# A transformer block on one core: attention output placed by transfers between SBUF tiles, and the choice and scatter of the mixture of experts rearranged

## The chip, the core and the metric

The kernel runs on one core of a Trainium2 chip. Five engines work in parallel and meet at semaphores: PE (TensorE, matrix products), DVE (VectorE), ACT (ScalarE), POOL (GpSimd) and SP (SyncE, which only issues transfers here). The metric is the time of the whole program in microseconds on the device; lower is better.

## What is computed

A transformer block over 4 x 1024 tokens of width 256: attention with 16 heads of width 16, a residual and a layer norm, then a mixture of 16 experts (the best two per token, and one shared expert), a residual and a layer norm.

```
x = layernorm(x + attention(x, w_qkv, w_proj))       # rope on q and k, softmax over 1024 keys
scores = sigmoid(x @ gate_w);  selected = top_k(scores + bias, 2)
weights = scores[selected] / sum(scores[selected])
shared = (silu(x @ shared_gate) * (x @ shared_up)) @ shared_down
routed = sum over the 2 experts e of weights[e] * ((silu(x @ g[e]) * (x @ u[e])) @ down[e])
x = layernorm(x + shared + routed)
```

## The kernel before

The program is a row of blocks. Within one, each engine has its own queue, whose order is written out by hand; between blocks all engines meet.

**Attention** (`attention`) goes through 16 units: 4 batches of 4 groups of 4 heads. A unit has 16 steps: two halves of 512 queries, each over 8 blocks of 128 keys. In step t PE makes the scores of four heads (L275), ACT takes their exponentials from PSUM (L405) and PE multiplies them with V into `acc_ps` (`values`, L308). The softmax needs each query's maximum first. So PE also makes scores 11 steps ahead with the queries on partitions (`maxima`, L290), in two groups per step in two PSUM buffers, `maxima_ps`, that only DVE's reduction frees (L454). Every eight steps `split_maxima` turns the maxima into two parts, PE transposes them (`turn_negmax`, L333), ACT copies them and SP places them as extra rows of the query stack (`place_negmax`, L233).

Some steps carry an extra: at steps 2 and 4 the projection of q and k of the unit after next (`project_qk`, L319, two matmuls of 512 columns per half), at 7, 10, 11 and 12 of a batch's last two units the projection of V of the next batch, one tile of 128 tokens each (`project_v`, L326). `extras_of` lists them and `step_table` gives each its PSUM bank. Projections of q and k are copied by ACT, swapped by SP (L212), multiplied with the rope angles by POOL (`rope`), and stacked by transfers from SP (`load_k_stack`, L225) and POOL (`load_q_stack`, L523). Eleven steps of maxima lead in before the first scores; V of batch 0 is projected in them.

At the end of a half ACT copies `acc_ps` (L412). It has four heads of 32 rows each: 16 of output, one that is the softmax's sum, as V has a column of ones there, and 15 unused. A step later PE transposes it into a maxima buffer (`turn_out`, L340), and DVE inverts the sums, which are then 16 numbers per partition (L474), and multiplies (L477, `normalise`), so that tokens lie on partitions in `attn`.

**Output projection, norm and router** (`attention_norm_router`) goes through 8 quads of 512 tokens. POOL sorts the heads of `attn` (L746), PE transposes them (L668), ACT copies them (L701), PE multiplies with `w_proj` (L659); DVE adds x, takes mean and variance, POOL the power -0.5 (L751), DVE applies both (L731); PE transposes the result (L677), ACT copies it (L704), PE makes the 16 router logits (L686), ACT the sigmoid (L707).

**Experts** (`moe`). PE and ACT run the shared expert in 8 quads, with POOL's product of gate and up between (`multiply`, L904). Beside it DVE chooses the two experts of each token (L1119 to L1130), PE counts (`count`, behind quad 2) and DVE works out the row of each token's copy in a list sorted by expert (L1133 to L1153, `slots`). Behind its eighth `multiply` POOL scatters the tokens into this list in DRAM, 64 indirect transfers of 128 rows (L933), 32 for each choice. Only when all have landed does SP load the first rows and the 80 tiles of routed experts begin.

**Combine** reads back the results, adds and norms.

Of the kernel before, what the change touches and what calls it, by code (L numbers as in the profile page):

```python
# [6 lines left out]
P = 128  # L7
# [5 lines left out]
HG = 4  # L13
# [3 lines left out]
HALF = 512  # L17
# [7 lines left out]
V_AT = [7, 10, 11, 12]  # L25
# [35 lines left out]
def extras_of(t):  # L61

    found = []
    if t >= 0:
        u, s = t // STEPS, t % STEPS
        if s in QK_AT and u + 2 < UNITS:
            found.append(("qk", u + 2, QK_AT.index(s)))
        if s in V_AT and u % GROUPS >= 2 and u // GROUPS + 1 < B:
            found.append(("v", u // GROUPS + 1, u % GROUPS % 2 * 4 + V_AT.index(s)))
    else:  # L70
        k = t + LEAD
        if k < 2:
            found.append(("qk", 1, k))
        if 1 <= k <= KT:
            found.append(("v", 0, k - 1))
# [4 lines left out]


def turned_at(t):

    return t > KT and t % KT == 1
# [7 lines left out]
def step_table():  # L92
# [7 lines left out]
    for t in range(-LEAD, ALL_STEPS + 2):  # L100
# [11 lines left out]
        if turned_at(t):  # L112
            at["out", t // KT - 1] = groups
            groups += 1
# [3 lines left out]
def attention(nc, x_t, w_units, cos_t, sin_t, eye, attn, rows_dram, spare_ids):  # L118
# [6 lines left out]
    with ExitStack() as ctx:  # L125
# [31 lines left out]
        acc_sb = sb("acc_sb", [P, HALF])  # L157
        recip = [sb(f"recip{p}", [P, 4, HG]) for p in range(2)]
# [36 lines left out]
        recip_done = sem("recip_done")  # L195
# [5 lines left out]
        PLACED = 2 * M_ROWS * 16  # L201

        @block.sync
        def _(sp):
# [22 lines left out]

            def place_negmax(w, h):
# [18 lines left out]
            for u in range(UNITS):  # L247
                w = u + 2
                if u + 1 < UNITS:
                    load_k_stack(u + 1)  # L250
                if w < UNITS:
                    swap(w, 0)
                place_negmax(u, 1)
                if w < UNITS:
                    swap(w, 1)
                    if w % GROUPS == GROUPS - 1 and w + 1 < UNITS:
                        sp.wait_ge(bank_filled, at["qk", w, 1] + 1)
                        load_x((w + 1) // GROUPS)
                if u + 1 < UNITS:
                    place_negmax(u + 1, 0)  # L260

        @block.tensor
        def _(pe):
# [33 lines left out]
            def values(t, half):  # L297
                kt, b = t % KT, t // (GROUPS * STEPS)
                g = t // STEPS % GROUPS
                if half == 0:  # L300
                    pe.wait_ge(bank_freed, at["score", t, HG - 1] + 1)
                    if t == 0:
                        pe.wait_ge(v_cleared, 4)
# [19 lines left out]
            def project_v(b, tile):  # L323
                out = bank(at["v", b, tile])
                for k in range(2):
                    last = nc.tensor.matmul(out[:, 0:D], xt_sb[:, k, tile * P:(tile + 1) * P],  # L326
                                            w_sb[:, k, :, 2 * HG * HD:3 * HG * HD], start=(k == 0), stop=(k == 1))
# [6 lines left out]

            def turn_out(half):
                n = at["out", half]
                pe.wait_ge(group_freed, n - (GROUP_RING - 1))
                pe.wait_ge(acc_copied, half + 1)
                for q in range(4):
                    last = nc.tensor.transpose(maxima_ps[n % GROUP_RING][:, q * P:(q + 1) * P], acc_sb[:, q * P:(q + 1) * P], eye_f[:, :])  # L340
                last.then_inc(group_filled, 1)
# [5 lines left out]
            for t in range(-LEAD, ALL_STEPS + 2):  # L347
# [24 lines left out]
                if turned_at(t):  # L372
                    turn_out(t // KT - 1)

        @block.scalar
        def _(act):
# [8 lines left out]
            def copy_v(b, tile):  # L385
                act.wait_ge(bank_filled, at["v", b, tile] + 1)
                if tile == 0:
                    act.wait_ge(v_cleared, 4)
                    if b >= 2:
                        act.wait_ge(pv_done, (b - 1) * GROUPS * STEPS)  # L390
                nc.scalar.copy(v_sb[b % 2][:, tile, :, 0:HD],
                               scores_ps[at["v", b, tile] % RING][:, 0:D].rearrange("p (h d) -> p h d", d=HD)).then_inc(bank_freed, 1)
# [37 lines left out]
        def _(dve):  # L430
# [39 lines left out]
            def normalise(half):  # L470
                n = at["out", half]
                dve.wait_ge(group_filled, n + 1)
                out4 = maxima_ps[n % GROUP_RING][:, 0:HALF].rearrange("p (t g c) -> p t g c", g=HG, c=VW)
                nc.vector.reciprocal(recip[half % 2][:, :, :], out4[:, :, :, HD]).then_inc(recip_done, 1)  # L474
                dve.wait_ge(recip_done, half + 1)
                dst = attn[:, half * (4 * HG * HD):(half + 1) * (4 * HG * HD)]
# [937 lines left out]
```

## Time and profile before

| | |
|---|---|
| time, median of three runs | 1257.56 us (1256.66 to 1257.87) |
| the profiled execution | 1259.91 us, its span 1258.1 us |
| attention | 0 to 832.5 us, first exponential at 68.51 |
| projection, norm, router | 832.5 to 908.3 us |
| shared expert, choice | 908.4 to 951.3 us |
| scatter | 951.45 to 1035.13 us |
| routed experts, combine | to the end |
| PE, DVE, ACT, POOL busy | 83%, 68%, 58%, 39% of the span |

The profile is of one execution. A start is in us from the span's beginning. "Idle before" is the time in which an engine had nothing to do ahead of an instruction, with the one that ended it. A busy PE isn't PE at its peak, as matmuls are pipelined. PEclk is the granted clock as a share of 2.4 GHz; 0.5 is 1.2 GHz. It was at the lower level from 46.15 to 83.70 us and at the upper one from there to 834.63; then at the lower one from 834.63 to 844.87, from 896.07 to 913.14 and from 957.51 to 1046.26.

### The profile page before, as it was taken

The numbers are of one execution on the slowest core, as the hardware profiler recorded it, in microseconds if no ns is written. First come the engines' busy times: TensorE is split into PE (matmuls) and PEld (weight loads), VectorE is DVE, ScalarE is ACT, GpSimd is POOL, SyncE is SP. The second block draws the span as 40 slices with busy tenths as digits, with TensorE's granted clock in tenths as the row PEclk, the third lists the DMA queues.
The fourth block names the chain that finished last, engine by engine and source line by source line (L and its number), as shares of the span: only waits on it lengthen the run. The fifth ranks groups of instructions, "written<-read, shape, count | busy, mean of one in ns | idle before, by whom it ended". The sixth has DMA issues, their size and how long they took to land. (4 is left out here: it accounts for less than half of the span.)

```text
span 1258.1 us, 21693 instructions
## 1 busy us (share of the span) xinstructions
PE 1039.5 (83%) x7794; PEld 511.5 (41%) x7795; DVE 850.0 (68%) x1173; ACT 725.6 (58%) x1435; POOL 489.0 (39%) x592
## 2 busy tenths in 40 slices
PE   1999999999999999999999999979892008999600
PEld 0433334443334343334343333348751007777500
DVE  3669888889888889887888899417382004445355
ACT  0148777778777778777777788833241002333235
POOL 5523342433532523533433440003126764555544
PEclk7669999999999999999999999989797558999955
DMA  5222331231430331430321331028102224444266
GB/s 145 42 35 61 94 61 50 70 60 37 113 65 31 69 74 39 102 82 31 69 64 49 65 80 42 2 62 280 29 4 71 96 101 139 151 138 149 93 197 203
DMA packets 66203, 105.21 MB, mean 84 GB/s; under 512 B 11840, under 2 KB 48064, under 8 KB 66112
## 3 DMA queue, kind: packets, MB, share of 16 engines
q1 hardware_dynamic: 50752, 61.94, 18.6%
q0 software_dynamic: 15360, 42.04, 11.8%
q8 instruction: 59, 0.97, 0.3%
q14 instruction: 32, 0.26, 0.1%
HBM read 36.76 MB, written 33.63 MB: 56 GB/s over the span
## 5 line engine op out<-in xcount | busy, mean ns | idle before, releaser
L454 DVE TENSOR_REDUCE negmax<-maxima_ps 128x1 f32<-128x1024 f32 x512 | 624.9, 1224 | 122.7 <-PE maxima_ps L290 119.4
L405 ACT ACTIVATE probs<-scores_ps 128x512 f32<-128x512 f32 x1024 | 557.2, 597 | 100.6 <-PE scores_ps L275 57.7
L290 PE MATMUL maxima_ps<-k_st,q_st 48*128 48x512 f32 x1024 | 374.5, 455 | 22.3 <-DMA k_st<-part 18.6
L275 PE MATMUL scores_ps<-q_st,k_st 50*128 50x512 f32 x1024 | 376.6, 447 | 0.0
L308 PE MATMUL acc_ps<-probs,v_sb 128*32 128x256 f32 x4096 | 328.7, 393 | 9.0 <-ACT acc_sb L412 8.6
L275 PEld LDWEIGHTS scores_ps<-q_st,k_st 50*128 50x128 f32 x1024 | 156.5, 186 | 203.3 <-ACT probs L405 158.8
L523 POOL DMA_DIRECT2D q_st<-part x192 | 96.0, 508 | 237.7 <-PE scores_ps L275 224.7
L290 PEld LDWEIGHTS maxima_ps<-k_st,q_st 48*128 48x128 f32 x1024 | 153.9, 189 | 33.9 <-issue 22.0
L308 PEld LDWEIGHTS acc_ps<-probs,v_sb 128*32 128x32 f32 x4096 | 81.7, 108 | 195.7 <-issue 115.6
L1059 ACT ACTIVATE gate<-bank 128x128 f32<-128x128 f32 x80 | 22.2, 277 | 150.1 <-PE bank L1002 150.1
L993 PE MATMUL bank<-idn,rows 128*128 128x128 f32 x160 | 31.4, 279 | 87.7 <-DMA rows<-rows_dram 87.4
L918 POOL DMA_INDIRECT out_dram<-x_t,result_row x80 | 77.1, 964 | 65.6 <-issue 30.9
L1101 DVE COPY rows_t<-bank 128x256 f32<-128x256 f32 x80 | 34.0, 424 | 93.8 <-PE bank L993 93.5
L1002 PE MATMUL bank<-weights,rows_t 128*128 x320 | 84.6, 388 | 1.2 <-issue 1.2
L503 POOL TENSOR_TENSOR term_s<-swapped,sin_sb 128x512 f32<-128x512 f32 x30 | 38.5, 1282 | 108.1 <-DMA swapped<-raw 108.1
L501 POOL TENSOR_TENSOR term_c<-raw,cos_sb 128x512 f32<-128x512 f32 x30 | 38.4, 1280 | 103.1 <-ACT raw L383 103.1
L319 PE MATMUL scores_ps<-xt_sb,w_sb 128*128 128x512 f32 x128 | 68.1, 659 | 8.1 <-DMA w_sb<-in_w_units 8.1
L933 POOL DMA_INDIRECT rows_dram<-x,slots x64 | 62.5, 977 | 19.3 <-issue 19.1
L383 ACT COPY raw<-scores_ps 128x512 f32<-128x512 f32 x32 | 18.7, 586 | 83.7 <-PE scores_ps L319 83.7
L1107 DVE TENSOR_TENSOR hidden<-bank,gate 128x128 f32<-128x128 f32 x80 | 23.3, 292 | 64.2 <-ACT gate L1059 64.2
L993 PEld LDWEIGHTS bank<-idn,rows 128*128 128x128 f32 x160 | 22.7, 144 | 96.7 <-issue 89.1
L1002 PEld LDWEIGHTS bank<-weights,rows_t 128*128 128x128 f32 x320 | 55.5, 194 | 6.9 <-issue 2.3
(125 smaller groups left out, 947.7 us busy)
## 6 DMA issues: line engine op xcount, KB each, us to landing
q_st<-part POOLq DMA_DIRECT2D x192, 64.0 KB, 4.5
rows_dram<-blank POOLq DMA_DIRECT2D x16, 642.5 KB, 3.6
rows<-rows_dram SPq DMA_DIRECT2D x20, 514.0 KB, 3.8
k_st<-part SPq DMA_DIRECT2D x64, 128.0 KB, 5.1
routed<-out_dram SPq DMA_DIRECT2D x16, 512.0 KB, 6.1
swapped<-raw SPq DMA_DIRECT2D x60, 128.0 KB, 2.0
xt_sb<-in_x_t SPq DMA_DIRECT2D x4, 1024.0 KB, 5.0
k_st<-part SPq DMA_DIRECT2D x64, 64.0 KB, 5.2
```

The source lines that it names most:

```text
L275: nc.tensor.matmul(out[:, :], k_st[w % 2][base:base + ROWS + M_ROWS, n % 2, s % KT * P:(s % KT + 1) * P].bitcast(F32R), q_st[w % 2][base:b ...
L290: mm = nc.tensor.matmul(maxima_ps[n % GROUP_RING][:, kh * HALF:(kh + 1) * HALF], q_st[w % 2][base:base + ROWS, qt // 4, j % 2, qt % 4 * P: ...
L308: last = nc.tensor.matmul(acc_ps[j * VW:(j + 1) * VW, cols], v_sb[b % 2][:, kt, g * HG + j, :], probs[t % PROBS][:, j, cols], start=(kt == ...
L319: last = nc.tensor.matmul(out[:, 0:HALF], w_sb[:, k, w % GROUPS, 0:2 * HG * HD], xt_sb[:, k, c * HALF:(c + 1) * HALF], start=(k == 0), sto ...
L405: nc.scalar.activation(probs[t % PROBS][:, n, :], scores_ps[at["score", t, n] % RING][:, :], ACT.Exp, scale=SCALE).then_inc(bank_freed, 1)
L454: nc.vector.tensor_reduce(negmax[m // KT][:, group_head(m, i), m // 2 % 4:m // 2 % 4 + 1], maxima_ps[n % GROUP_RING][:, :], AX.X, ALU.max, ...
L503: nc.gpsimd.tensor_tensor(term_s[:, :], swapped[:, cols], sin_sb[:, cols], ALU.mult).then_inc(terms_done, 1)
L523: pool.dma_start(q_st[w % 2][stack_rows, :, pair, :], part[j * HD:(j + 1) * HD, n // 2, :].rearrange("d (a t) -> d a t", a=2)).then_inc(q_ ...
L918: nc.gpsimd.indirect_dma_start(out_dram, bass.IndirectOffsetOnAxis(result_row[par][:, t:t + 1], 0), result[par][:, t, :], None).then_inc(d ...
L933: nc.gpsimd.indirect_dma_start(rows_dram, bass.IndirectOffsetOnAxis(slots[:, k * TILES + t:k * TILES + t + 1], 0), x1[:, t, :], None).then ...
L993: last = nc.tensor.transpose(rows_t_ps[k % 2][:, c * P:(c + 1) * P], rows[q][:, k % QUAD, c * P:(c + 1) * P], idn[:, :])
L1002: last = nc.tensor.matmul(gate_up_ps[n][:, 0:2 * F], rows_t[n][:, c * P:(c + 1) * P], weights[:, bass.ds(at + c * 2 * F, 2 * F)], start=(c ...
```

## The change

Attention. `turn_out` and DVE's `normalise` go. V's columns 16 to 31 are all ones, so the accumulator has the sum in 16 rows for each head, beside 16 rows of output. ACT copies it into one of two tiles, and SP places its parts by eight transfers: outputs to `attn_t`, with channels on partitions, and sums to `sums[c]` (`place_out`). When a pair of units is complete, DVE inverts its sums two units later in four pieces of 128x256, at steps 2 and 4 (`invert`), and POOL multiplies (`normalise`). V is projected two tiles at a time, at steps 7 and 11. The last pair is finished in the next block.

Norm and router. No sorting, transposing and copying of the attention output; two projection buffers; ACT applies the norm; loops written out. DVE chooses the experts here, in three parts. The constants of the choice are loaded here.

Experts. `count` comes first. POOL does two of its eight products before the scatter and the others between scatters of the first choice. The row buffers lie in `x1_t`.

```diff
-V_AT = [7, 10, 11, 12]
+V_AT = [7, 11]
...
+            def place_out(half):
+                u, h = half // 2, half % 2
+                b, c = u // GROUPS, u // 2 % 2
+                cols = slice(h * HALF, (h + 1) * HALF)
+                sp.wait_ge(acc_copied, half + 1)
+                if u >= 4:
+                    sp.wait_ge(normalised, (u // 2 - 2) * 2 + h + 1)
+                for j in range(HG):
+                    to = (u % 2 * HG + j) * HD
+                    sp.dma_start(attn_t[to:to + HD, b, c, cols], acc_sb[h][j * VW:j * VW + HD, :]).then_inc(moved[h], 16)
+                    sp.dma_start(sums[c][to:to + HD, cols], acc_sb[h][j * VW + HD:(j + 1) * VW, :]).then_inc(moved[h], 16)
...
                 if u + 1 < UNITS:
                     load_k_stack(u + 1)
+                if u > 0:
+                    place_out(2 * u - 1)
                 if w < UNITS:
                     swap(w, 0)
                 place_negmax(u, 1)
...
+                place_out(2 * u)
                 if u + 1 < UNITS:
                     place_negmax(u + 1, 0)
...
             def copy_acc(half):
                 act.wait_ge(pv_done, (half + 1) * KT)
-                if half > 0:
-                    act.wait_ge(group_filled, at["out", half - 1] + 1)
-                nc.scalar.copy(acc_sb[:, :], acc_ps[:, :]).then_inc(acc_copied, 1)
+                if half >= 2:
+                    act.wait_ge(moved[half % 2], half // 2 * MOVED)
+                nc.scalar.copy(acc_sb[half % 2][:, :], acc_ps[:, :]).then_inc(acc_copied, 1)
...
+            def invert(pair, h, part):
+                width = HALF // 2
+                cols = slice(h * HALF + part * width, h * HALF + (part + 1) * width)
+                if part == 0:
+                    dve.wait_ge(moved[h], (2 * pair + 2) * MOVED)
+                nc.vector.reciprocal(sums[pair % 2][:, cols], sums[pair % 2][:, cols]).then_inc(inverted, 1)
...
+                if t >= 2 * STEPS and t % STEPS in QK_AT:
+                    invert(t // (2 * STEPS) - 1, t // STEPS % 2, QK_AT.index(t % STEPS))
...
+            def normalise(pair):
+                b, c = pair // 2, pair % 2
+                for h in range(2):
+                    cols = slice(h * HALF, (h + 1) * HALF)
+                    pool.wait_ge(inverted, (pair * 2 + h + 1) * 2)
+                    nc.gpsimd.tensor_tensor(attn_t[:, b, c, cols], attn_t[:, b, c, cols], sums[c][:, cols], ALU.mult)\
+                        .then_inc(normalised, 1)
...
             for p in range(2):
-                nc.gpsimd.memset(v_sb[p][:, :, :, :], 0.0).then_inc(v_cleared, 1)
+                nc.gpsimd.memset(v_sb[p][:, :, :, HD:VW], 1.0).then_inc(v_cleared, 1)
...
                     load_q_stack(u + 1)
+                if u >= 3 and u % 2 == 1:
+                    normalise((u - 3) // 2)
```

In the block of norm and router: SP's first transfers, ahead of those of `wp_sb`, `idn`, `wg_sb` and `x_q`; PE's order (`project` waits for the sum of the quad before last, the last two also for POOL's products, `turn` for ACT's `apply`); `apply`; and DVE's order, in which `normalise(g)` is sum, `bn_stats`, `bn_aggr`, variance plus eps, a wait for POOL's power and the shift, and `choose` the 13 operations of L1119 to L1130 for a part of the quads:

```diff
+            for j in range(HG):
+                to = (HG + j) * HD
+                sp.dma_start(attn_t[to:to + HD, B - 1, 1, HALF:L], acc_sb[1][j * VW:j * VW + HD, :]).then_inc(last_moved, 16)
+                sp.dma_start(sums[1][to:to + HD, HALF:L], acc_sb[1][j * VW + HD:(j + 1) * VW, :]).then_inc(last_moved, 16)
...
+            for g in range(QUADS + 3):
+                if g < QUADS:
+                    project(g)
+                if 2 <= g < QUADS + 2:
+                    turn(g - 2)
+                if g >= 3:
+                    route_logits(g - 3)
...
+                for t in range(QUAD):
+                    last = nc.scalar.activation(x1[:, g * QUAD + t, 0:D], summed[g % 2][:, t, :], ACT.Identity,
+                                                bias=shift[g % 2][:, t:t + 1], scale=rstd[g % 2][:, t:t + 1])
...
+            nc.vector.reciprocal(sums[1][:, 0:HALF], sums[1][:, 0:HALF]).then_inc(inverted, 1)
+            for g in range(QUADS):
+                normalise(g)
+                if g == 1:
+                    dve.wait_ge(last_moved, 2 * HG * 16)
+                    nc.vector.reciprocal(sums[1][:, HALF:L], sums[1][:, HALF:L]).then_inc(inverted, 1)
+                if g == 6:
+                    choose(0, 4, 0)
+            choose(4, 2, 1)
+            choose(6, 2, 2)
```

In the experts' block:

```diff
             place_ids(0)
-            for q in range(QUADS):
+            for q in range(2):
                 multiply(q)
             pool.wait_ge(slots_set, 1)
...
                 for t in range(TILES):
+                    if k == 0 and t % 4 == 0 and 2 <= t // 4 + 1 < QUADS:
+                        multiply(t // 4 + 1)
                     nc.gpsimd.indirect_dma_start(rows_dram, bass.IndirectOffsetOnAxis(slots[:, k * TILES + t:k * TILES + t + 1], 0),
...
+            count()
             for q in range(QUADS + 1):
...
-                if q == 2:
-                    count()
```

## Rows read from the trace of the kernel before

**Rows 1.** Windows: busy us (and instructions) of each engine, PE's clock, DMA, GB/s.
```profile
400.00:600.00 200.00, 197.78 (x1705) 78.74 (x1697) 170.72 (x167) 156.36 (x301) 72.71 (x96) 1.00 0.27 62
...
832.50:908.30 75.80, 65.38 (x384) 58.98 (x384) 39.89 (x112) 18.87 (x25) 16.17 (x17) 0.85 0.47 149
...
908.40:951.30 42.90, 42.56 (x122) 23.85 (x122) 34.55 (x50) 18.63 (x31) 12.31 (x9) 0.94 0.05 12
951.30:1035.20 83.90, 1.99 (x8) 1.44 (x8) 2.45 (x2) 1.48 (x3) 62.79 (x65) 0.54 0.28 99
```

**Rows 2.** Timeline of DVE in unit 9 (starts, us, idle before).
```profile
516.72 4.92 DVE L454 TENSOR_REDUCE negmax<-maxima_ps 128x1 f32<-128x1024 f32 x4 [1.92 <-PE maxima_ps L290]
...
523.56 2.46 DVE L454 TENSOR_REDUCE negmax<-maxima_ps 128x1 f32<-128x1024 f32 x2 [1.39 <-PE maxima_ps L290]
526.28 8.60 DVE L454 TENSOR_REDUCE negmax<-maxima_ps 128x1 f32<-128x1024 f32 x7 [0.26 <-PE maxima_ps L290]
```

**Rows 3.** Timeline of ACT in units 9 and 10.
```profile
516.51 4.72 ACT L405 ACTIVATE probs<-scores_ps 128x512 f32<-128x512 f32 x8
...
523.35 2.26 ACT L405 ACTIVATE probs<-scores_ps 128x512 f32<-128x512 f32 x4
...
533.13 0.59 ACT L412 COPY acc_sb<-acc_ps 128x512 f32<-128x512 f32 x1
533.60 1.12 ACT L405 ACTIVATE probs<-scores_ps 128x512 f32<-128x512 f32 x2
534.97 1.09 ACT L405 ACTIVATE probs<-scores_ps 128x512 f32<-128x512 f32 x2 [0.25 <-PE scores_ps L275]
536.79 1.09 ACT L405 ACTIVATE probs<-scores_ps 128x512 f32<-128x512 f32 x2 [0.73 <-PE scores_ps L275]
538.28 8.46 ACT L405 ACTIVATE probs<-scores_ps 128x512 f32<-128x512 f32 x14 [0.40 <-PE scores_ps L275]
...
554.27 0.59 ACT L412 COPY acc_sb<-acc_ps 128x512 f32<-128x512 f32 x1
...
587.75 2.32 ACT L405 ACTIVATE probs<-scores_ps 128x512 f32<-128x512 f32 x4
...
591.28 2.31 ACT L405 ACTIVATE probs<-scores_ps 128x512 f32<-128x512 f32 x4
```

**Rows 4.** Groups by line on DVE: busy us, mean ns of one, idle before.
```profile
L477 DVE TENSOR_TENSOR attn<-maxima_ps,recip 128x256 f32<-128x256 f32 x25 | 10.6, 425 | 0.9
...
L474 DVE RECIPROCAL recip<-maxima_ps 128x16 f32<-128x16 f32 x25 | 6.2, 247 | 0.0
...
L1167 DVE RECIPROCAL score_sum<-score_sum 128x32 f32<-128x32 f32 x1 | 0.4, 354 | 0.0
```

**Rows 5.** One line on SP's queue: shortest, median, longest ns of an issue.
```profile
L225 SPq DMA_DIRECT2D k_st<-part x64: 584/679/2087, 20.1 to 749.1; - x64
```

**Rows 6.** Timeline of PE in the lead-in: four matmuls of one V tile.
```profile
54.13 2.07 PE L326 MATMUL scores_ps<-w_sb,xt_sb 128*128 128x256 f32 x4
```

**Rows 7.** Timeline of PE, norm and router: a projection, a quad's logits.
```profile
875.26 3.70 PE L659 MATMUL proj_ps<-wp_sb,attn_t 128*128 128x256 f32 x16
...
900.45 3.43 PE L686 MATMUL logits_ps<-wg_sb,x_t 128*128 128x16 f32 x16
```

**Rows 8.** One line on ACT, in the combine.
```profile
L1251 ACT ACTIVATE scaled<-summed,shift_g,rstd_g x32: 583/585/601, 1217.5 to 1254.1; 128x256 f32<-128x256 f32 x32
```

**Rows 9.** Timeline, experts' block: DVE's first count, slots, an addition; a scatter.
```profile
925.22 0.69 DVE L1133 COPY totals<-bank 128x512 f32<-128x512 f32 x1 [1.42 <-PE bank L971]
...
933.94 0.20 DVE L1153 CAST slots<-score 128x64 uint32<-128x64 f32 x1
...
953.98 1.23 DVE L1174 TENSOR_TENSOR attn<-attn,x 128x1024 f32<-128x1024 f32 x1 [1.11 <-ACT attn L1050]
954.17 1.88 POOL L933 DMA_INDIRECT rows_dram<-x,slots  x1 [0.30 <-issue]
```

**Rows 10.** Groups by line on POOL, experts' block.
```profile
L904 POOL TENSOR_TENSOR shared_t<-gate_t,up_t 128x512 f32<-128x512 f32 x8 | 12.1, 1508 | 25.9 <-ACT up_t L1045 25.9
```

More of the change, by code:

```diff
@@ L484, in _ @@
                 first_rope(h)
[L485 removed]
+            for t in range(-LEAD, ALL_STEPS):
                 r = t + LEAD
@@ L691, in _, with project @@
-            pe.wait_ge(small, 3 * 16)
-            in_turn(pe, QUADS, 2, 3, quad, QUADS // 2)
+            def project(g):
+                if g >= 2:
+                    pe.wait_ge(summed_done, g - 1)
+                if g >= QUADS - 2:
+                    pe.wait_ge(normalised, g - (QUADS - 2) + 1)
+                for t in range(QUAD):
+                    for c in range(2):
+                        last = nc.tensor.matmul(proj_ps[g % 2][:, t * D:(t + 1) * D],
+                                                attn_t[:, g // 2, c, g % 2 * HALF + t * P:g % 2 * HALF + (t + 1) * P],
+                                                wp_sb[:, c, :], start=(c == 0), stop=(c == 1))
+                last.then_inc(proj_ready, 1)
@@ new lines, in score @@
+            def score(g):
+                act.wait_ge(logits_ready, g + 1)
+                nc.scalar.activation(router[:, g * (QUAD * EXPERTS):(g + 1) * (QUAD * EXPERTS)], logits_ps[:, :],
+                                     ACT.Sigmoid).then_inc(router_done, 1)
+            for g in range(QUADS + 3):
+                if g < QUADS:
+                    apply(g)
+                if 2 <= g < QUADS + 2:
+                    copy_turned(g - 2)
+                if g >= 3:
+                    score(g - 3)
@@ L729, in quad @@
                 dve.wait_ge(rstd_done, g + 1)
[L730 to L735 removed]
+                nc.vector.scalar_tensor_tensor(shift[g % 2][:, :], meanvar[:, :, 0], -1.0, rstd[g % 2][:, :],
+                                               ALU.mult, ALU.mult).then_inc(shift_done, 1)
@@ new lines, in _, with __init__ @@
+            normalise(0)
+            for g in range(QUADS):
+                pool.wait_ge(var_done, g + 1)
+                if g >= 2:
+                    pool.wait_ge(x1_done, g - 1)
+                nc.gpsimd.tensor_tensor(rstd[g % 2][:, :], var_eps[:, :], half_power[:, :], ALU.pow).then_inc(rstd_done, 1)
+                if g == 2:
+                    normalise(1)
+class Choice:
+    def __init__(self, sb):
+        self.idn = sb("idn", [P, P])
+        self.before_sb = sb("before_sb", [P, P])
+        self.restart = sb("restart", [P, EXPERTS, TILES])
+        self.tile_no = sb("tile_no", [P, ROUTED_TILES])
+        self.result_id = sb("result_id", [P, 2 * TILES], U32)
+        self.chosen = sb("chosen", [P, 2, TILES, EXPERTS])
+        self.both_b = sb("both_b", [P, TILES, EXPERTS], BF16)
@@ L764, in moe @@
+def moe(nc, x1, x1_t, total, router, choice, weights, gains, rows_dram, out_dram):
     SLOT = 16
```

339 lines of the change are left out of this document (144 added, 195 removed).

## The prediction

> **What bounds it now.** I read the busy shares, then windows by stage [rows 1]. In attention (200 us of it shown) PE is full and DVE and ACT near it. In output projection, norm and router (832.5 to 908.3) PE leads, 65 of 76 us. In the shared expert's stage (908.4 to 951.3) PE is full. Then comes the scatter, 84 us in which only POOL works.
>
> In attention I went to ACT's and DVE's timelines. The reader is to see the beat: seven maxima of DVE in a row take 8.60 us, 1.23 each, and a step has two of them and four exponentials, so a plain step is 2.46 us [rows 2]. DVE has nothing to spare in it. It is idle only where PE does something else: 1.92 us beside the first projection block, 1.39 beside the second, where `split_maxima` comes too [rows 2].
>
> **Attention: what goes.** Behind an accumulator copy, pairs of exponentials start at 533.60, 534.97, 536.79, 538.28: 1.37, 1.82, 1.49 us apart, where 1.23 is plain [rows 3]. The 0.14 in the first is the copy's, which stays. The 0.59 in the second is `turn_out`'s four transposes; the 0.26 in the third is DVE's `normalise` (0.247 + 0.425 [rows 4]) holding a maxima buffer. So 0.85 us per half goes. The loop has 31, the last without maxima: 30 x 0.85 + 0.59 = **26.1 us**. Behind the last copy the block ends without transposes, reciprocal and product: 0.6 + 0.7 = **1.3 us**.
>
> V blocks: a one-tile block makes a step 3.53 (587.75 to 591.28), 1.07 more. A block of twice the work, as the new ones are, is the qk block: 516.51 to 523.35 are two steps, 6.84, so 4.4 for its own, 1.97 more [rows 3]. Two for four in six units: 6 x (4.28 - 3.94) = **2 us**.
>
> **Attention: what comes.** A reciprocal of 128x256 isn't in the trace. It has 0.247 for 16 elements, 0.354 for 32, and a simple product of 256 at 0.425 [rows 4], of which 0.16 is fixed if an element takes a cycle's 1.04 ns. The slope is 0.107/16 = 6.7 ns: 0.354 + 224 x 0.0067 = 1.85 us. Lower bound, with 0.16 fixed and (0.354 - 0.16)/32 = 6.1 ns: 1.7. Upper bound, nothing fixed: 8 x 0.354 = 2.8, which the slope makes unlikely beyond 2.2. I take 1.85, the one drawn through both rows.
>
> The Trainium skill, "VectorE: DVE Perf Modes", on why the pipe has eight slices, says reciprocal iterates a divide with a repeat count of 8. Were that eight cycles an element at the page's 0.96 GHz, 32 elements would be 0.27 and with the fixed part 0.43, where the row has 0.354; by the page the estimate for 256 is 2.3 us, and the rival (a) below would be the forecast. The row speaks against it.
>
> Beside the first block 1.85 + 0.05 fits the 1.92. Beside the second the split comes too (1.9 + 0.45 against 1.97): DVE is 0.4 late. In the plain beat a maxima buffer is free about 0.4 us before PE wants it, and the step behind has 0.2 us more for the negmax transpose: nearly free, **0.5 us** in all. At 2.2 us DVE is 1.1 late, PE stalls 0.45 per unit, some 6.5 us in all.
>
> Units 14 and 15 project nothing, yet `invert` runs there. Unit 14 would be two halves of 21.14 (533.13 to 554.27 [rows 3]) less 2 x 0.85 = 40.6 us. DVE has 32 x 1.23 + 2 x 0.45 + 2 x 1.9 = 44.1: 3.5 more, less 0.4 that the buffers absorb. In unit 15 one piece falls among the last ten maxima: 1.4. **Cost 4.5 us.**
>
> The transfers: SP issues between tiles cost 0.68 (median) [rows 5], 5.4 for the eight of a half. Behind `place_out(2u-1)` stand `swap(w, 0)`, `place_negmax(u, 1)`, `swap(w, 1)`. Stacks and outputs end 11 us into a unit, so `swap` comes 1.4 us later; the negmax of step 8 is ready only at 19 us. Behind `place_out(2u)`, issued by 32 us, stands the negmax of step 13, ready at 40. `copy_acc` now waits for transfers issued nearly a unit earlier; behind it stand all exponentials, but it never waits. POOL's `normalise` (2 x 1.28 us) waits for DVE's second piece at step 4; rope behind it starts 8 us later and ends about 32 us into a unit of 44 to 48, when the next stacks want it. All hidden; without the cover each us late would be PE's.
>
> Lead-in: V comes in four double blocks at k = 1 to 4 for eight single ones. DVE's beat there is about 3.25 us. A single block at half clock, 2.07 [rows 6], with 1.3 of maxima, just hides; a double one, 4.1 + 1.3, lies 2.1 over. Two of the four meet full clock (some 1.2 in all), one or two half. **3.5 us lost**; from 5 gained (the clock stays up with denser work) to 6 lost (it returns later).
>
> Attention: 26.1 + 1.3 + 2 - 0.5 - 4.5 - 3.5 = **21 us gained**.
>
> **Norm and router.** Times from the stage's start. Eight transfers (5 us) go ahead of wp, idn and wg, so PE starts at 8.4, not 3.6. Sixteen projection matmuls take 3.70 at full clock [rows 7], 6.5 at half, where the first come: quads 0 and 1 done at 15 and 19.5. Then PE's 3.70 + 1.04 + 1.86 rule, about 6.1 a quad overlapped, without the attention transposes' 0.9, and DVE's 4.5 (sum to rstd 4.3, shift 0.2), its 128x512 reciprocal (3.6) behind quad 1, and ACT's application, 4 x 0.585 = 2.3 by the combine's form [rows 8]. Quad g's projection waits for the sum of quad g-2, its turning for ACT's application, 6.8 behind DVE's start on it; DVE starts on quads 0 to 3 at 15, 19.5, 28 (the reciprocal between), 32.5. So quads 2 to 7 are projected at 23, 27.5, 33.5, 41 (quad 2's turning waits until 35), 47, 53. DVE puts `choose(0, 4)` ahead of quad 7: 13 operations of 256 elements, 0.425 + 0.035 each: 6.0, from 51.5. Quad 7 is normed at 62, applied at 64.5, then turned and routed: 16 router matmuls take 3.43 at the half clock that this tail has today [rows 7], half that at full. So 69 or 74, and the last `choose`, 13 x 0.33 = 4.3, ends at 73.5 to 78. Today 75.8. I take 77: **1 us lost**.
>
> **Scatter.** Today the first scatter is 43 us into the last expert stage, behind the eighth `multiply`, though the slots are there at 934.14 [rows 9]. Now the choice is done, the count goes first, and its chain to the slots is 8.9 us (925.22 to 934.14 [rows 9]): 10.6. Two multiplies are done at 12. First scatter at **12.6**, 30.4 earlier. Its 84 us take in six multiplies of 1.5 + 0.1 [rows 10]: 9.6. Expert quads come every 5.2 us (PE's 43 us for eight), the stream wants one every 6.7: no wait. But DVE's later work now lies beside it. A scatter issue of 1.88 instead of 0.96 stands beside an addition of DVE's [rows 9, 10]; the three scatters beside 2.5 us of DVE lost 1.1, 0.44 for one. DVE's two-input work there is 8 x 1.23 + 3 = 13 us: 5.7. Bounds: 0, if it falls into gaps, and 13. Gain 30.4 - 9.6 - 5.7 - 0.7 (its chain beside the first multiplies) = **14.4 us**. Tiles and combine stay.
>
> The Trainium skill, "SBUF — State Buffer", on the engine ports, has DVE and GpSimd take their shared pair for a whole instruction, the loser fully blocked. By that the loss would be the upper bound and the gain 7; the 1.88 agrees in kind, the three together don't in size.
>
> **Sum.** 21 - 1 + 14.4 = 34.4. The profiled execution took 1259.91 (span 1258.1), the median is 1257.56, 2.35 less; no term hangs on the difference. 1257.6 - 34.4 = **1223 us**.
>
> **Rivals.**
> (a) DVE bounds attention: a reciprocal of 2.2 to 2.3, or rope's operations holding some. For: DVE's 44.1 per unit is within 0.4 of PE's 44.4. Against: the slope. 1223 + 7 to 15 = 1230 to 1238.
> (b) The other side: every piece at 2.2 and held by one POOL operation of 1.28. 40.3 + 2 x 3.5 = 47.3 per unit against 44.4, 14 units: 40 more, 1258 to 1265. It decides from 3.3 us a piece. Against: a single-source operation.
> (c) Full exclusion in the scatter, or the expert's ring (ACT's gates wait for `multiply`) holds it: 7 to 14 us less gained, 1230 to 1237.
> (d) The lead-in keeps full clock and the contention is small: 1209 to 1215.
> (e) The transfers aren't hidden: a negmax lands late. Each us per half costs 30; the margins of 6 us speak against it.
>
> **Chances.** Forecast (1215 to 1230) 0.55, (a) 0.14, (c) 0.10, (d) 0.14, (b) 0.04, (e) 0.03. The range 1208 to 1239 holds the forecast, (a), (c) and (d), less their tails. A measurement here tells 0.2%, 2.5 us. Faster 0.94, same 0.01, slower 0.05.
>
> **What would show it.** Units of 44.4 and 48.4 us, not 46.1 and 50.4; no idle of 0.73 and 0.40 behind the accumulator copy; reciprocal at 1.85; PE waiting for DVE in units 14 and 15; first exponential at 72, not 68.5; norm stage 77; first scatter 12.6 into its stage. It is wrong if the reciprocal is over 2.3, the clock in the lead-in differs, or the stream stretches by more than 13 us.

## The result and the profile after

The changed kernel took 1254.26 us (median; 1242.27 to 1265.05) against 1258.34 for the kernel before (1256.20 to 1261.80): a ratio of 0.993, with an interval of 0.990 to 0.995. Run again later (a2 below) it gave 1240.99 against 1258.6, 0.989 (0.984 to 0.994). The ratios compare the executions as a set, without the two above 1262 us; the medians alone give 0.997 and 0.986. So it is faster, by 4 and by 18 us in the two series, and not by the 34 that were forecast; both times lie above the forecast's range, which ended at 1239.

The times of one program fall into groups: near 1242 us at a mean granted clock of 0.90, near 1255 at 0.887, near 1264 at 0.881. I show the profiled execution of a2 (1240.11 us, span 1238.3), and that of the first series (1265.05, span 1263.2) where the two differ.

Span by span, kernel before against a2:

| stretch | before | a2 | gained | forecast |
|---|---|---|---|---|
| start to the norm stage | 832.56 | 808.15 | 24.4 | 21 |
| norm, router, choice | 75.83 | 101.58 | −25.8 | −1 |
| to the last scatter issue | 126.75 | 106.33 | 20.4 | 14.4 |
| rest | 222.97 | 222.23 | 0.8 | 0 |
| sum | 1258.1 | 1238.3 | 19.8 | 34.4 |

Two of the three parts gained more than forecast. The third, norm, router and choice, lost 25 us that the forecast didn't have. In the 1265.05 execution the four are 1.0, −25.7, 18.2 and 1.3: there the attention lost 23 us of its gain besides.

**Attention.** Windows of a2. The first stands beside that of [rows 1]: DVE went from 171 to 186 busy us in 200, PE is full still. The second is the norm stage's: PE works 63 of 102 us there.

```profile
400.00:600.00 200.00, 197.51 (x1719) 76.64 (x1715) 185.58 (x165) 159.83 (x304) 81.98 (x108) 1.00 0.38 82
808.10:909.70 101.60, 63.21 (x320) 57.10 (x320) 46.22 (x129) 26.64 (x49) 10.68 (x11) 0.73 0.38 118
```

ACT behind an accumulator copy (timeline of a2). In [rows 3] the pairs there came 1.37, 1.82 and 1.49 us apart; the idle times of 0.73 and 0.40 are gone, and six exponentials run at the plain beat.

```profile
492.83 0.59 ACT L413 COPY acc_sb<-acc_ps 128x512 f32<-128x512 f32 x1
493.30 1.12 ACT L406 ACTIVATE probs<-scores_ps 128x512 f32<-128x512 f32 x2
494.68 3.55 ACT L406 ACTIVATE probs<-scores_ps 128x512 f32<-128x512 f32 x6 [0.26 <-PE scores_ps L286]
```

DVE beside the two projection blocks (timeline of a2), then its group of pieces. The gaps of 1.92 and 1.39 [rows 2] now hold a piece each; beside the second, split and piece are done before PE has to wait for a maxima buffer. Units take 44.43 and, with V blocks, 48.28 us (46.12 and 50.38 before).

```profile
498.55 1.74 DVE L476 RECIPROCAL sums<-sums 128x256 f32<-128x256 f32 x1
500.55 4.92 DVE L455 TENSOR_REDUCE negmax<-maxima_ps 128x1 f32<-128x1024 f32 x4 [0.26 <-PE maxima_ps L301]
505.51 0.17 DVE L466 CAST negmax_parts<-negmax 128x16 fp32r<-128x16 f32 x1
505.71 0.17 DVE L468 TENSOR_TENSOR negmax_parts<-negmax,negmax_parts 128x16 f32<-128x16 f32 x1
505.81 1.74 DVE L476 RECIPROCAL sums<-sums 128x256 f32<-128x256 f32 x1
507.47 2.38 DVE L455 TENSOR_REDUCE negmax<-maxima_ps 128x1 f32<-128x1024 f32 x2
...
L476 DVE RECIPROCAL sums<-sums 128x256 f32<-128x256 f32 x22 | 38.4, 1743 | 0.0
```

**Units 14 and 15**, where nothing is projected. PE in unit 14, first in the 1265.05 execution:

```profile
730.37 0.49 PE L301 MATMUL maxima_ps<-k_st,q_st 48*128 48x512 f32 x1 [0.63 <-DVE negmax L455]
...
736.91 0.49 PE L301 MATMUL maxima_ps<-k_st,q_st 48*128 48x512 f32 x1 [0.86 <-DVE negmax L455]
...
737.25 0.58 PE L301 MATMUL maxima_ps<-k_st,q_st 48*128 48x512 f32 x1
737.76 1.08 PE L319 MATMUL acc_ps<-probs,v_sb 128*32 128x256 f32 x8
```

and in a2:

```profile
731.46 0.49 PE L301 MATMUL maxima_ps<-k_st,q_st 48*128 48x512 f32 x1 [0.63 <-DVE negmax L455]
...
738.00 0.49 PE L301 MATMUL maxima_ps<-k_st,q_st 48*128 48x512 f32 x1 [0.86 <-DVE negmax L455]
```

The waits are the same to 10 ns: a piece of 1.74 us stands where no projection covers it. In the first execution the granted clock falls right behind the second (1.08 us for eight value matmuls instead of 0.64). It comes back at 764.6, and is at half again from 798.7 to the attention's end. In that execution units 14 and 15 take 54.5 and 54.2 us to the last exponential, in a2 43.1 and 42.1. I call the slow one a slow tail. Its second fall comes 2.8 us behind a wait of another kind: at 795.98 PE has waited 0.96 us for a negmax of unit 15. In a2 this wait is 0.68 us, at 785.38, and no fall follows.

The windows of unit 14, first in that execution and then in a2, say it in one column, PEclk:

```profile
720.00:774.00 54.00, 52.23 (x386) 18.11 (x378) 41.78 (x38) 35.98 (x68) 7.21 (x14) 0.75 0.25 52
```

```profile
720.70:763.70 43.00, 40.96 (x388) 15.35 (x386) 42.01 (x39) 36.16 (x68) 7.58 (x15) 1.00 0.33 66
```

**Norm and router.** PE in a2, its idle time in brackets (quads 0 to 2 are one row; the rest of the loop, where it waits 1.5 us twice, is left out):

```profile
818.36 13.14 PE L677 MATMUL proj_ps<-wp_sb,attn 128*128 128x256 f32 x48 [11.43 <-DMA wg_sb<-in_gate_w]
831.34 1.04 PE L688 MATMUL x_t_ps<-idn,x 128*128 128x128 f32 x8
832.21 3.62 PE L677 MATMUL proj_ps<-wp_sb,attn 128*128 128x256 f32 x16
845.20 1.94 PE L688 MATMUL x_t_ps<-idn,x 128*128 128x128 f32 x8 [9.37 <-ACT x_t L723]
...
872.22 3.70 PE L677 MATMUL proj_ps<-wp_sb,attn 128*128 128x256 f32 x16
...
890.83 1.94 PE L688 MATMUL x_t_ps<-idn,x 128*128 128x128 f32 x8 [10.65 <-ACT x_t L723]
```

ACT's timeline beside it:

```profile
833.49 2.08 ACT L717 ACTIVATE x<-summed,shift,rstd 128x256 f32<-128x256 f32 x4 [2.27 <-DVE shift L772]
842.09 2.08 ACT L717 ACTIVATE x<-summed,shift,rstd 128x256 f32<-128x256 f32 x4 [6.52 <-DVE shift L772]
844.07 0.98 ACT L723 COPY x_t<-x_t_ps 128x1024 f32<-128x1024 f32 x1
...
887.71 2.08 ACT L717 ACTIVATE x<-summed,shift,rstd 128x256 f32<-128x256 f32 x4 [10.32 <-DVE shift L772]
889.69 0.99 ACT L723 COPY x_t<-x_t_ps 128x1024 f32<-128x1024 f32 x1
```

Quad 0 is turned by 832.4, and ACT is idle for 6.52 us from 835.6. Yet the copy of quad 0 runs at 844.07, since `apply(2)` stands ahead of `copy_turned(0)` in ACT's program, and `apply(2)` waits for DVE's shift of quad 2. PE's next turning has one buffer and waits for the copy, and the projections behind it wait too. At the end it is worse: `copy_turned(5)` stands behind `apply(7)`, `apply(7)` waits for quad 7's norm, and DVE does `choose(0, 4)` before that:

```profile
877.42 0.43 DVE L784 TENSOR_TENSOR biased<-router,bias_sb 128x256 f32<-128x256 f32 x1 [3.15 <-ACT router L727]
...
882.91 0.43 DVE L794 TENSOR_TENSOR both_b<-chosen 128x256 bf16<-128x256 f32 x1
883.26 1.22 DVE L759 TENSOR_TENSOR summed<-proj_ps,x_q 128x1024 f32<-128x1024 f32 x1
```

The group view of the stage adds it up, 23 us before the turnings:

```profile
L688 PE MATMUL x_t_ps<-idn,x 128*128 128x128 f32 x64 | 11.1, 330 | 23.0 <-ACT x_t L723 23.0
```

**Scatter.** POOL's timeline in a2 around one `multiply`, and its groups:

```profile
935.91 0.96 POOL L998 DMA_INDIRECT rows_dram<-x,slots  x1 [0.30 <-issue]
936.89 1.27 POOL L968 TENSOR_TENSOR shared_t<-gate_t,up_t 128x512 f32<-128x512 f32 x1
938.33 1.01 POOL L998 DMA_INDIRECT rows_dram<-x,slots  x1 [0.17 <-issue]
...
L998 POOL DMA_INDIRECT rows_dram<-x,slots x64 | 63.9, 999 | 18.5 <-issue 17.9 <-PE bank L1027 0.3 <-POOL x L960 0.3
L968 POOL TENSOR_TENSOR shared_t<-gate_t,up_t 128x512 f32<-128x512 f32 x8 | 11.9, 1490 | 9.9 <-ACT up_t L1107 9.7
```

The first issue comes 14.2 us into the experts' stage (43.1 before), and the last ends 92.1 later (83.7 before). A `multiply` puts the next issue 2.42 us behind the last instead of 1.26, so it costs 1.2.

An issue takes 0.96 us, and more when it starts beside an instruction of DVE with two inputs in SBUF. In [rows 9] the addition ends at 955.21 and the issue at 956.05, 0.84 behind it. In the 1265.05 execution an issue starts 0.04 us after an addition and ends 0.83 behind its end (timelines of DVE and POOL):

```profile
976.82 1.23 DVE L1222 TENSOR_TENSOR attn<-attn,x 128x1024 f32<-128x1024 f32 x1 [4.83 <-ACT attn L1112]
976.86 2.02 POOL L998 DMA_INDIRECT rows_dram<-x,slots  x1 [0.30 <-issue]
```

So how much is lost depends on how many issues happen to start beside one: the 64 issues take 63.9 us in a2 and 67.6 in that execution, where 64 x 0.96 is 61.4.

### The profile page after: what moved, and what is told of

It reads as the page before. It is cut to its first block and busy times, and to the rows that moved or that the text cites. A ratio compares the mean times of both kernels' runs of the same rounds, so it can differ in the third digit from the quotient of the medians.

```text
span 1263.2 us, 21495 instructions
## 1 busy us (share of the span) xinstructions
PE 1034.1 (82%) x7601; PEld 497.6 (39%) x7603; DVE 869.7 (69%) x1141; ACT 730.6 (58%) x1443; POOL 501.1 (40%) x598
## 5 line engine op out<-in xcount | busy, mean ns | idle before, releaser
L301 PE MATMUL maxima_ps<-k_st,q_st 48*128 48x512 f32 x1024 | 381.2, 459 | 27.0 <-DMA k_st<-part 17.8
L286 PE MATMUL scores_ps<-q_st,k_st 50*128 50x512 f32 x1024 | 389.2, 460 | 1.0 <-DMA q_st<-negmax_t 1.0
L319 PE MATMUL acc_ps<-probs,v_sb 128*32 128x256 f32 x4096 | 341.2, 406 | 8.0 <-ACT acc_sb L413 8.0
L286 PEld LDWEIGHTS scores_ps<-q_st,k_st 50*128 50x128 f32 x1024 | 159.7, 192 | 222.4 <-ACT probs L406 181.2
L1057 PE MATMUL bank<-idn,x_t 128*128 128x128 f32 x160 | 31.4, 279 | 55.0 <-DMA x_t<-rows_dram 54.8
L998 POOL DMA_INDIRECT rows_dram<-x,slots x64 | 67.6, 1056 | 18.7 <-issue 17.8
L529 POOL TENSOR_TENSOR attn<-attn,sums 128x512 f32<-128x512 f32 x14 | 18.0, 1286 | 123.6 <-DVE sums L476 123.5
```

What stands on the lines that cost most here:

```text
L286: nc.tensor.matmul(out[:, :], k_st[w % 2][base:base + ROWS + M_ROWS, n % 2, s % KT * P:(s % KT + 1) * P].bitcast(F32R), q_st[w % 2][base:b ...
L301: mm = nc.tensor.matmul(maxima_ps[n % GROUP_RING][:, kh * HALF:(kh + 1) * HALF], q_st[w % 2][base:base + ROWS, qt // 4, j % 2, qt % 4 * P: ...
L319: last = nc.tensor.matmul(acc_ps[j * VW:(j + 1) * VW, cols], v_sb[b % 2][:, kt, g * HG + j, :], probs[t % PROBS][:, j, cols], start=(kt == ...
L998: nc.gpsimd.indirect_dma_start(rows_dram, bass.IndirectOffsetOnAxis(slots[:, k * TILES + t:k * TILES + t + 1], 0), x1[:, t, :], None).then ...
```

## The experiments

Each kernel is the changed one with the edit shown, unless said otherwise. Times are medians, and the ratios are to the kernel before on the same chip, which took 1259.2 us for the first four, 1258.6 for the next four and 1259.65 for the last three.

**e1_act_order.** ACT's loop of the norm stage:

```
-                if g < QUADS:
-                    apply(g)
                 if 2 <= g < QUADS + 2:
                     copy_turned(g - 2)
                 if g >= 3:
                     score(g - 3)
+                if g < QUADS:
+                    apply(g)
```

> One edit to the changed kernel: in the norm block ACT's queue has copy_turned(g-2) and score(g-3) ahead of apply(g) instead of behind it. Theory A (the stage is long because a copy that is ready stands behind apply(g), which waits for DVE's quad g, so that two quads take one loop through project, DVE, apply, copy, turn, logits): the stage falls from 101.5 us to 75 to 80, PE's wait for x_t's copy (23 us) is gone, quads come 6.1 to 6.5 us apart at full clock. Rival B (it is long because it starts at the lower clock and starts late): at most 5 us less, quads stay 7 us apart. Whole program: A some 22 us less than the changed kernel, B under 5. The attention part stays as it is in both.

Measured 1223.86 us (1222.76 to 1231.85), ratio 0.974 (0.970 to 0.978). The stage takes 84.9 us instead of 101.6. PE's waits for the copy shrink from 9.37 and 10.65 to 0.78, 2.30 and 6.49 (timeline of PE, e1):

```profile
834.79 1.06 PE L688 MATMUL x_t_ps<-idn,x 128*128 128x128 f32 x8 [0.78 <-ACT x_t L723]
...
843.40 1.06 PE L688 MATMUL x_t_ps<-idn,x 128*128 128x128 f32 x8 [2.30 <-ACT x_t L723]
844.93 2.87 PE L698 MATMUL logits_ps<-wg_sb,x_t 128*128 128x16 f32 x16 [0.47 <-ACT router L727]
847.64 6.11 PE L677 MATMUL proj_ps<-wp_sb,attn 128*128 128x256 f32 x16
...
877.65 1.94 PE L688 MATMUL x_t_ps<-idn,x 128*128 128x128 f32 x8 [6.49 <-ACT x_t L723]
```

Two lines moved in one queue are worth 17 us: theory A, and the largest part of the missing gain. It is less than theory A's 22, as the stage stays above its 75 to 80 and PE's wait is shorter but not gone.

**e2_late_invert.** The last pair's four pieces run behind the last maxima instead of beside units 14 and 15:

```
-                if t >= 2 * STEPS and t % STEPS in QK_AT:
+                if 2 * STEPS <= t < (UNITS - 2) * STEPS and t % STEPS in QK_AT:
...
+                if t == ALL_STEPS - LEAD:
+                    for h in range(2):
+                        for piece in range(2):
+                            invert(UNITS // 2 - 2, h, piece)
```

> One edit: the four reciprocals of the seventh pair leave steps 2 and 4 of units 14 and 15 and run in one go when DVE's last maxima are done (unit 15, step 5). Theory C (the clock falls at 737 us because DVE's reciprocals leave PE idle for 0.6 and 0.9 us in unit 14, where no projection block covers them): PE stays at the upper level to the end of maxima at least, units 14 and 15 take 40.6 and some 41.5 us, attention ends at about 802 instead of 831. Rival D (the clock falls because these units have less work for PE now that the transposes are gone): the four reciprocals' 5 us at most are gained, and the clock still falls in unit 14 or 15, attention ends at 815 to 826. The norm stage stays at about 100.

Measured 1236.34 us (1233.81 to 1238.54), 0.982 (0.980 to 0.985). Unit 14 takes 40.6 us, and attention ends at 803.3, as theory C says. PE has as little work here as in the changed kernel, and its clock stays up, which speaks against rival D. All four executions have a clock of 0.902 to 0.904, none a slow tail.

**e3_filler.** The pieces stay; PE issues the scores of every odd step of units 14 and 15 twice, into the same bank.

> One edit: in units 14 and 15 each of the four score matmuls of an odd step is issued twice into the same bank (same values), so PE has more to do there; the reciprocals stay where they are. It adds up to 16 x 0.85 us of PE work, part of it on the path. Theory C: the stalls are still there, so the clock falls in unit 14 as before and attention ends at 831 or later. Rival D: the clock stays up, each step is 2.5 to 3.3 us instead of 4.32, attention ends at 810 to 818. Norm stage as before, about 100.

Measured 1249.23 us (1247.99 to 1249.59), 0.992 (0.990 to 0.994). The clock stays up in all four executions (0.904 to 0.905), and the work costs more than an undisturbed tail: 95.2 us for the two units against 85.3 (windows of e3's units 14 and 15). It doesn't decide between C and D, as it was meant to: with the longer steps PE no longer waits for DVE at all, busy 47.90 of 47.90 us, so the stalls that theory C needs are gone too.

```profile
720.30:768.20 47.90, 47.90 (x420) 21.15 (x418) 42.32 (x39) 35.98 (x68) 7.59 (x15) 1.00 0.29 60
768.20:815.50 47.30, 47.16 (x379) 20.68 (x381) 15.76 (x15) 35.76 (x67) 2.00 (x3) 1.00 0.09 27
```

**e4_order_late.** The edits of e1 and e2 together.

> Both edits, ACT's order and the late reciprocals. A and C: 75 to 80 us for the norm stage and attention's end at 802, whole program about 1210 to 1215. If B and D hold: over 1235.

Measured 1220.10 us (1217.42 to 1222.82), 0.970 (0.968 to 0.972); stage 85.2. The two gains add up without a remainder that can be told. The expected 1210 to 1215 was missed by what the stage is above 75 to 80.

**a2_after_again.** No edit.

> The changed kernel once more, nothing edited. Its twelve runs so far fell into groups: four at 1242.3 to 1243.9 us (granted clock 0.899 to 0.901), six at 1253.8 to 1256.7 (0.885 to 0.888), two at 1262.6 and 1265.1 (0.880, 0.882). Theory T (the clock falls in units 14 and 15, when PE waits for DVE there): the runs fall in the same groups, and the profiled one shows it: near 1243 us with units 14 and 15 of 43 and 41 us and no half clock in them, near 1255 with one half-clock stretch there, near 1264 with two. Rival U (the groups come from elsewhere, the lead-in or the experts): the profiled run has the half clock in unit 14 whatever its time.

Measured 1240.11, 1240.91, 1241.08 and 1253.13 us (clock 0.902 to 0.903, once 0.889). The profiled one, near 1242, has no half clock in units 14 and 15, as theory T says, and the norm stage of 101.6 all the same. With the first series and e1 that makes 20 executions with the pieces uncovered, of which 10 were slower, by 8 to 14 us or by some 21, at a lower mean clock. Only the one at 1265.05 was seen to fall in units 14 and 15; for the nine others it is inferred from time and clock, as no execution near 1254 was profiled. In the seven kernels with the pieces moved (e2, e4 to e9) there are 28 executions and none such. Eight of the ten are in the first series; without it the count is 2 of 8 against 0 of 28, so the link is likely and not proven.

**e5_order_late_small.** e4, with the eight transfers of the last half issued by SP behind the x load of quad 1, not ahead of wp, idn and wg.

> The fourth experiment's kernel (1220.1 us, norm stage 85.2) with the last half's eight transfers issued behind the second x quad instead of ahead of wp, idn and wg. Theory S (the late start is paid in full): PE starts 4.5 us into the norm stage, not 9.8, the stage takes 80 us and the kernel 1215. Rival R (the first projections at half clock and the second reciprocal, which now gets its sums 6 us later, use the time up): stage 84 to 85, kernel 1219 to 1221.

Measured 1214.73 us (1213.40 to 1215.81), 0.965 (0.964 to 0.967). PE starts 4.4 us into the stage, which takes 79.3: theory S, paid in full.

**e6_choose_last** (the "seventh kernel" of later expectations; its own calls e5 the fifth). e5 and

```
-                if g == 6:
+                if g == 7:
                     choose(0, 4, 0)
```

> The same with choose(0, 4), 6.0 us of DVE, behind the norm of quad 7 instead of ahead of it. Theory S (it delays quad 7's sum, and so the last turning, logits and choice): beside quad 7's application, turning and logits, some 9 us, it is hidden, the stage is 4.5 us shorter than with the fifth kernel (75 to 76) and the kernel 1210. Rival R (DVE isn't the last link, ACT and PE are): no difference to the fifth kernel. Third way: the two choices behind it queue up and the stage is 1 to 2 us longer.

Measured 1209.50 us (1206.82 to 1211.48), 0.961 (0.960 to 0.963): the fastest kernel that computes the whole block. The stage takes 75.9 us, 3.4 less than in e5: theory S, a little below its 4.5. PE's longest wait before one of the last turnings is 2.44 us (timeline of e6), where it was 10.65 in a2.

```profile
862.61 1.94 PE L692 MATMUL x_t_ps<-idn,x 128*128 128x128 f32 x8 [2.44 <-ACT x_t L727]
```

**b1_double_v.** The kernel before, with V projected in blocks of two tiles as in the changed one, and nothing else of the change.

> The kernel before with one part of the change alone: the V projection in blocks of two tiles (four in the lead-in, two in each of six later units). As the prediction had it: 2.0 us gained in the units, 3.5 lost in the lead-in, where the first exponential comes at 72 instead of 68.5, so 1259 + 1.5 = 1260.5. Rival L (a double block in the lead-in is hidden, since the clock comes back as early or earlier): first exponential at 67.8 to 68.5, 2 us gained in the units, 1256.5.

Measured 1256.73 us (ten executions, 1251.63 to 1263.99) against 1258.6: 0.998 (0.997 to 1.000), about 2 us and at the edge of what can be told. Units with V take 49.98 instead of 50.38 us, 2.4 in six. The first exponential comes at 68.6, as before (68.5): nothing was lost in the lead-in, rival L. The same stretch of the lead-in, first in the kernel before and then in b1, shows why:

```profile
46.20:55.80 9.60, 9.60 (x23) 5.35 (x23) 6.70 (x6) 0.74 (x2) 9.08 (x14) 0.50 0.29 46
```

```profile
46.20:55.80 9.60, 7.04 (x28) 4.15 (x28) 7.81 (x7) 1.17 (x2) 9.08 (x14) 1.00 0.29 40
```

With the denser blocks the clock stays full to 55.9 us, where it fell at 46.2, and PE does 28 matmuls in 7 us instead of 23 in 9.6. In the eleven other traces with the double blocks this stretch has a mean clock of 0.87 to 1.00. Every kernel with the double blocks has its first exponential at 67.8 to 69.0.

**e7_small_totals.** e6, and in DVE's additions `total[:, of_quad, 0:4]` and `x1[:, of_quad, 0:4]` for the full tiles. It leaves most of the shared expert out of the result.

> The seventh kernel (e6, 1209.5 us; first to last scatter issue 91.7 us) with DVE's eight additions to the shared total cut from 1024 elements to four of each tile (the shared expert's sum is left incomplete). The prediction's contention term: 13 us of two-input work of DVE at 0.44 each, 5.7 us of scatter time, would go: 86 us and a kernel of 1204 to 1205. Rival N (DVE's additions fall beside POOL's own gaps, or cost the issues nothing): at most 1.5 us shorter, 1208 to 1210.

Measured 1208.49 us (1208.13 to 1208.62), 0.960 (0.958 to 0.961). The stream takes 90.9 us instead of 91.7, but the two don't start alike: the first issue comes 12.8 us into the stage here and 14.15 in e6, before any addition has run. In e1, e2, e4 and e5, where it comes at 12.7 to 12.8, the stream takes 93.0 to 93.2. From the stage's start to the last issue's end it is 103.7 here, 105.8 in e6 and 105.8 to 106.3 in seven other traces that have the additions (108.5 in the 1265.05 execution). So these cost 2.1 us: less than half of the forecast's 5.7 for all of DVE's two-input work, and a little more than rival N's 1.5 for the scatter; the whole time lies in rival N's range. The issues still are 1.5 us over 64 x 0.96 (62.9), by DVE's other work.

**e8_one_piece.** e6, each half's sums inverted in one instruction beside the first block (`cols` spans the half, `part == 1` does nothing, POOL's wait halves).

> The seventh kernel with each half's sums inverted in one piece of 512 beside the first projection block, instead of 256 beside each. The piece takes 3.35 us, the block's gap is 1.92, so DVE is 1.4 late, and by the prediction 0.4 of it is absorbed: 1.0 of PE's time a unit, plain units of 45.4 instead of 44.4, 12 us over units 2 to 13, less what the second block then has free (0.4 of the split): kernel 1217 to 1222. Rival F (the rings absorb a late piece, as they did with the split): units stay at 44.4 and the kernel at 1209 to 1211.

Measured 1219.02 us (1216.78 to 1223.42), 0.969 (0.967 to 0.971): 9.5 slower than e6, as expected, so rival F is out. Plain units take 45.25, V units 49.10, each 0.8 longer. The late reciprocal (timeline of DVE, e8) delays four maxima, and the 1.33 us free beside the second block come too late to help.

```profile
501.95 3.34 DVE L476 RECIPROCAL sums<-sums 128x512 f32<-128x512 f32 x1
505.21 4.55 DVE L455 TENSOR_REDUCE negmax<-maxima_ps 128x1 f32<-128x1024 f32 x4
...
511.61 1.22 DVE L455 TENSOR_REDUCE negmax<-maxima_ps 128x1 f32<-128x1024 f32 x1 [1.33 <-PE maxima_ps L301]
```

**e9_multiplies_first.** e6, with `for q in range(QUADS): multiply(q)` ahead of the scatters, as before the change.

> The seventh kernel with all eight multiply(q) ahead of the first scatter, as in the kernel before, all else as changed. By the prediction's terms for this part alone the first scatter comes 43 us into the stage instead of 14, the six multiplies (9.6 us by the prediction, 8.7 by the trace of after) leave the stream again: 20 us slower, 1229 to 1230. Rival O (the order matters less, since the tiles behind the scatter wait for something else, such as the shared expert's down projection): under 10 us slower.

Measured 1231.58 us (1230.98 to 1233.10), 0.978 (0.977 to 0.980): 22.1 slower than e6. Against the kernel before, each on its chip, that is 21. The first scatter comes 43.9 us into the stage, and the stream takes 83.7 again. Rival O is out.

## Why the prediction was wrong

**The halves' gain, 26.1 + 1.3: right.** Units are 44.43 and 48.28 us where 44.4 and 48.4 were said. The block's end shrank from 3.59 us behind the last exponential to 2.34, 1.25.

**The reciprocal, 1.85: right, a little high.** 1.743 for 256 elements and 3.34 to 3.35 for 512 give 6.3 ns an element, between the forecast's two slopes of 6.1 and 6.7. Rival (a) needed 2.2. The estimate made from the Trainium skill, "VectorE: DVE Perf Modes" (why the pipe has eight slices), 2.3 us, doesn't agree with the measured 1.743. That DVE had so little left was right too: e8 puts 1.4 us of lateness on the first block and it costs 0.8 a unit; the forecast's way of counting said 1.0.

**V blocks, 2: right** (2.4 in b1). The 1.97 of a double block should have been 1.92 by its own rows (6.84 less two plain steps), and the term 2.6.

**Units 14 and 15, 4.5: right in size, and it missed what can follow the wait.** Unit 14 was to be 43.7 us; it is 43.07, and 40.6 without the pieces (e2); with unit 15, 41.0 against 39.2, the cost is 4.3. But in ten of twenty executions the kernel was 8 to 14 or some 21 us slower, and the one trace of them shows the clock at half behind those waits. That rival wasn't named. It makes 23 of the 25 us between 1240.11 and 1265.05; for the executions near 1255 it is inferred. Moving the pieces takes the waits and the slow executions away together (none in 28), and so does e3's added work; its four executions alone would say little. Why the clock falls in one execution and not in the next stays open.

**Lead-in, −3.5: wrong.** It cost nothing, the first exponential is at 68.3. The forecast priced the double blocks at the clock of the kernel before; with them the clock stayed up for 9.7 us more (b1). This half of rival (d) came true, and accounts for the attention's 24.4 against 21.

**Norm and router, −1: the step that failed.** The walk let each quad's turning wait for "ACT's application" and for nothing else, and had DVE and PE run their chains as data allow. It never wrote down ACT's own order, `apply(g)`, `copy_turned(g-2)`, `score(g-3)`, and the single buffer `x_t_ps` behind it. Of the 24.6 us between the walk's 77 and the measured 101.6, e1 gives back 16.7 (101.6 to 84.9). The late start, said to be 8.4 and in truth 10.2, was in the walk with most of its price; e5 shows it to be worth 5.9 in all (85.2 to 79.3). `choose(0, 4)` ahead of quad 7 was in the walk too; it costs 3.4 (79.3 to 75.9, e6), and before e1 it came through ACT's queue on top: the 10.65 of PE's wait. Of the 8 us between e1's 84.9 and the walk's 77, 6.1 are there when `choose(0, 4)` starts, 57.6 into e1's stage where the walk had 51.5. Before that DVE waits 4.82 us for quad 5's projection, which takes 6.11 us at half clock; the walk had half clock for the first projections and the tail alone. The start is 1.3 later than in the walk, and ACT's table load, 1.28, wasn't in it. These three lie in the 6.1, but no run tells their shares apart.

**Scatter, 14.4: right in kind, too small; the contention was priced by the wrong measure.** The first scatter was said to come at 12.6 and came at 14.2 (12.7 to 14.3 in the nine other traces with this order). A `multiply` costs 1.2, not 1.6, since it is shorter than it was (1.27 for most, 1.51 in [rows 10]) and takes the place of an issue gap: six make 7.2, not 9.6. The contention was to be 5.7; the rest of the stretch in a2, 8.4 − 7.2, is 1.2, and e7 finds 2.1 for the additions. The prediction charged every microsecond of DVE's two-input work, at 0.44 or, as its bound, at 1. What counts is which issues start beside such an instruction: each of these ends 0.8 to 1.0 us behind the instruction's end, as if it had begun there, and the others lose little or nothing. So the same 64 issues were 1.5 us over 64 x 0.96 in e7, 2.1 in e6, 3.7 in e1 and e5, and 6.2 in the 1265.05 execution. The Trainium skill, "SBUF — State Buffer" (who interferes with whom), has the loser of the shared pair fully blocked when DVE has two SBUF inputs and GpSimd reads SBUF; the single issues agree with that, in e6 1.43 and 1.81 us instead of 0.96, and the bound of 13 doesn't follow from it. e9 puts what POOL's new order is worth at 21 to 22 us, where its expectation said 20.

**Rivals.** (b), (c) and (e) didn't come: no unit is held, the contention is smaller than forecast, and SP's queue makes no negmax late (its eight issues of a half end 5 us or more before the next negmax transfers, at 709.3 and 732.0 against 715.6 and 737.0 in a2). The wait of 0.68 us for a negmax in unit 15 is of the uncovered pieces: e2 has none. Both halves of (d) came true, a cheap lead-in and little contention, and the norm stage outweighed them.

The sum with the measured terms is 24.4 − 25.8 + 20.4 + 0.8 = 19.8; with ACT's order put right it would have been 36.5, and e1 measured 35. That e1's 1223.86 is the forecast's 1223 is luck in part: its norm stage is still 8 us above the walk's, and attention and scatter gained some 11 more than forecast.

## What to carry to other kernels

When a stage's order is written by hand, walk every engine's queue, not only the data: for each instruction write what stands ahead of it and what that waits for. An in-order engine that holds an early stage's cheap copy behind a late stage's input passes the delay to everyone; put what frees a buffer first. And look at the last rounds of a pipelined loop by themselves: work that hides beside a projection is uncovered where the projections have run out, and a stall under a microsecond on PE there can be followed by tens of microseconds at half clock, as in one trace here. When two engines get in each other's way, count the instructions that meet, not the time that both are busy.

## What the runs showed of the hardware

- Two waits of PE, 0.63 and 0.86 us, 6.5 us apart in a stream otherwise full, stand in two executions of one program, and in e1's trace to 10 ns. In one of the three the granted clock went to half right behind the second, in the others it stayed at full. Why they differ isn't known.
- Denser work early can cost nothing: at the same place in the lead-in, 28 matmuls at full clock took 7.04 us, 23 at half took 9.60.
- A scatter issue of POOL (0.96 us) that starts beside an instruction of DVE with two inputs in SBUF ends 0.8 to 1.0 us behind that instruction's end: 2.02 us where it starts 0.04 behind the addition's start, 1.24 to 1.29 where it starts 0.8 behind it. Few do: eight such additions, 10 us in all, cost a stream of 64 issues 2.1 us (e7). In the 1265.05 execution, where more met, the issues were 4.7 us longer together than in e7.
- A reciprocal on DVE took 1.743 us for 128x256 and 3.34 for 128x512 (f32, SBUF to SBUF), 6.3 ns an element.
